# Delta stage: the chunk loops of VectorE, ScalarE and GpSimd written out

## What was changed

The argument `looped=False`, which TensorE already has, is given on the other three engines too, so their steps 1 to 12 are written out with constants for the chunk number. Nothing is changed in what an engine does or in which order.

```diff
@@ vector
-            pairs(dve, projections, averages, products, doublings, end, ORDER_DVE)
+            pairs(dve, projections, averages, products, doublings, end, ORDER_DVE, looped=False)
@@ scalar
-            pairs(act, projections, averages, products, doublings, end, ORDER_ACT)
+            pairs(act, projections, averages, products, doublings, end, ORDER_ACT, looped=False)
@@ gpsimd
-            pairs(pool, projections, averages, products, doublings, end, ORDER_POOL)
+            pairs(pool, projections, averages, products, doublings, end, ORDER_POOL, looped=False)
```

## The program it belongs to

```python
q = silu(short_conv(hidden_states @ Wq, conv_q))   # k, v, mix_inp alike
q = silu(q); k = silu(k)
...
o_d, S = delta_rule_chunkwise(q_d, k_d, v_d, beta_d)
ema_out, ema_state = ema_rule(v_d, gamma_d)
o = (1.0 - mix[..., None]) * o_d + mix[..., None] * ema_out
out = rms_norm(o, rms_w).reshape(b, l, H * dv) @ Wo
...
x = _layernorm(x + attn(x))
x = _layernorm(x + ffn(x))
```

## The kernel as it stood

| | before |
|---|---|
| median of 3 runs | 2663.51 us (2662.63 to 2665.82) |
| profiled execution | 2660.0 us, span 2658.2 us |
| instructions | 51470 |
| TensorE busy | 2427.8 us (91%) |
| VectorE busy | 1542.8 us (58%) |
| ScalarE busy | 1229.6 us (46%) |
| GpSimd busy | 1243.0 us (47%) |
| DMA queue of kind instruction, q8 | 60 packets, 0.98 MB |
| DMA queue of kind instruction, q14 | 34 packets, 0.28 MB |

### Its profile

How to read it: one execution, slowest core, us unless ns; L and a number is a source line. 1 busy time by engine, 2 the same in 40 slices (tenths; PEclk the granted TensorE clock), 3 DMA queues, 4 the chain that set the end, 5 groups by cost and what they waited for, 6 DMA issues and landing times.

```text
span 2658.2 us, 51470 instructions
## 1 busy us (share of the span) xinstructions
PE 2427.8 (91%) x15345; PEld 1960.5 (74%) x15345; DVE 1542.8 (58%) x4386; ACT 1229.6 (46%) x3278; POOL 1243.0 (47%) x1802
## 2 busy tenths in 40 slices
PE   4898888888785799999999999999999999999997
PEld 4787878778774477777777777777777777777776
DVE  3778878788861355545454554555555555555554
ACT  3555555555530244444444444444444444444443
POOL 1555564655541443434444343435444454544542
PEclk8899999999995799999999999999999999999999
DMA  3000000000004000000000000000000000000000
GB/s 88 1 5 9 5 9 5 5 9 5 9 9 166 5 1 0 0 0 0 0 0 0 0 0 0 0 1 9 9 12 8 12 8 12 8 8 12 8 12 9
DMA packets 28454, 30.41 MB, mean 11 GB/s; under 512 B 5353, under 2 KB 27207, under 8 KB 28359
## 3 DMA queue, kind: packets, MB, share of 16 engines
q1 hardware_dynamic: 26632, 28.88, 3.3%
q10 hardware_dynamic: 1728, 0.26, 0.1%
HBM read 20.75 MB, written 8.39 MB: 11 GB/s over the span
## 4 chain that ended last, share of the span: by engine, by line
PE 56%; ACT 3%; DVE 3%; issue 3%; POOL 1%; DVEq 0%; POOLq 0%; ACTq 0%
PE f_H L1334 11%; PE f_O L1281 9%; PE f_S L1259 7%; PE f_F L1235 6%; PE f_H L1348 6%; PE f_F L1236 6%; PE f_T L1269 5%; PE f_F L1245 2%; ACT L1580 2%; ACT f_E L1580 1%; DVE f_masked L1422 1%; PE f_H L1337 1%; PE f_T L1293 1%; PE f_H L1321 1%; PE f_H L1301 1%
## 5 line engine op out<-in xcount | busy, mean ns | idle before, releaser
L1334 PE MATMUL f_H<-f_zT,r_w 128*128 128x128 f32 x2560 | 309.8, 277 | 1.3 <-DVE r_uT L1480 0.8
L1334 PEld LDWEIGHTS f_H<-f_zT,r_w 128*128 128x128 f32 x2560 | 298.8, 193 | 1.7 <-DVE r_uT L1480 1.0
L1580 ACT ACTIVATE f_E<-f_masked,f_nmax 128x256 f32<-128x256 f32 x512 | 255.1, 499 | 85.3 <-DVE f_nmax L1422 83.9
L1259 PE MATMUL f_S<-f_kT,f_qT 64*128 64x256 f32 x1024 | 289.5, 405 | 0.7 <-issue 0.7
L1422 DVE CUSTOM_DVE_ANT_0 f_masked<-r_mask,f_S 128x256 f32<-128x256 f32 x512 | 194.6, 417 | 150.7 <-PE f_S L1259 136.8
L1433 DVE COPY f_ET<-f_T 128x512 f32<-128x512 f32 x256 | 176.1, 688 | 171.3 <-PE f_T L1269 171.2
L1281 PEld LDWEIGHTS f_O<-f_V,f_ET 128*128 128x128 f32 x2048 | 243.6, 192 | 22.8 <-issue 21.2
L1281 PE MATMUL f_O<-f_V,f_ET 128*128 128x64 f32 x2048 | 256.5, 273 | 1.1 <-DVE f_ET L1433 1.1
L1259 PEld LDWEIGHTS f_S<-f_kT,f_qT 64*128 64x128 f32 x1024 | 171.5, 187 | 106.4 <-issue 87.0
L1658 POOL TENSOR_TENSOR f_rn<-f_rf,r_nhalf 128x8 f32<-128x8 f32 x128 | 213.9, 1671 | 10.7
L1697 POOL TENSOR_SCALAR f_ve<-f_mv 128x1 f32<-128x1 f32 x64 | 15.1, 235 | 431.0 <-DVE f_mv L1463 431.0
(11 more groups left out here) (233 smaller groups left out, 5341.5 us busy)
## 6 DMA issues: line engine op xcount, KB each, us to landing
x_norm<-r_X SPq DMA_DIRECT2D x32, 128.0 KB, 1.7
f_xn<-x_norm SPq DMA_DIRECT2D x32, 128.0 KB, 2.1
out_dram<-f_y SPq DMA_DIRECT2D x32, 128.0 KB, 1.7
r_X<-in_x_dram SPq DMA_DIRECT2D x2, 1792.0 KB, 11.1
r_wqkv<-in_wqkv_dram SPq DMA_DIRECT2D x1, 3072.0 KB
r_w<-in_w_dram SPq DMA_DIRECT2D x2, 1364.0 KB, 11.5
r_rope<-in_rope_dram SPq DMA_DIRECT2D x1, 2048.0 KB
r_w<-in_w_dram SPq DMA_DIRECT2D x2, 640.0 KB
```

The source lines that it names most:

```text
L1259: mm = pe.matmul(bank[:, j * 256:(j + 1) * 256], qT[rows, c, :], kT[b][rows, c, :, :].rearrange("p a k -> p (a k)"), start=True, stop=True)
L1334: mm = pe.matmul(bank[:, i * W:(i + 1) * W], w1[:, l, k, cols], zT[:, k, :], start=(k == 0), stop=(k == 1))
L1580: e = act.activation(E[g % 2][:, j, :], masked[g % 2][:, j, :], ACT.Exp, scale=-1.0, bias=nmax[:, h:h + 1], accum_out=psum_e[:, head_of(g, ...
```

## Expected

The prediction took each 46 us Delta step as bound by a chain through the four engines, VectorE closest to its limit. With no gain counted and 1 us allowed against, it forecast 2664 us, range 2657 to 2672 us.

## Timing with the edit

Run time stayed within half a per cent, up by 0.23%.

The changed kernel takes 2667.04 us (median of 22 runs, 2661.31 to 2672.22), the kernel before in the same job 2660.59 us (22 runs, 2658.12 to 2665.82). The ratio is 1.0023, with a 95% interval of 1.0017 to 1.003: slower by 0.23%, some 6 us.

What follows compares the result with a forecast made beforehand.

Steps and rivals of the forecast that it cites:

- nothing gained, up to 1 us lost: Delta stage: no gain counted for removing register arithmetic and branches, 1 us against allowed for longer code of three engines.
- loops cost nothing in a step: Delta steps: last looped step 45.89 us, written-out one 45.92 us, so registers and branch cost nothing the step's chain shows.
- the long steps stay as they are: Eleven looped Delta steps: 4.9 us more than 11 x 45.92, mostly in single steps, cause unknown; if all the loops', 2658.6 us.
- longer code could cost 3.1 us in every second step: Delta steps, three engines' longer code: a 3.1 us hole in half the new steps, 18.6 us, 2682 us; slower: 0.18.

## Review

### Why the prediction held for the plain steps and missed the long ones

**The terms.** The kernel before is called looped here and the changed one unrolled. A step is one chunk of the Delta stage, 45.9 us when nothing disturbs it; its mark is VectorE's first write of a_r, and thirteen steps lie between the first and the fourteenth mark. Some steps are 1.6 or 3.1 us longer. A costly fall is a stretch of 3.4 or 6.8 us at half TensorE clock that begins 11.6 to 12.9 us behind the mark, after an idle stretch of TensorE of mostly 1.3 or 1.4 us; a harmless fall is one that begins 1.9 to 2.3 us behind the mark and costs nothing.

**Main cause.** The changed kernel is 0.23% slower (2667.04 against 2660.59 us) because TensorE's granted clock falls to half at the costly place in more of its steps. In the profiles of before and after, the falls at that place cost 6.4 and 12.8 us, and the thirteen steps together differ by 6.0 us. With ten extra matmuls in the idle stretch ahead of that place the unrolled and the looped kernel took the same time, at ratios of 0.9999 (0.999 to 1.0008) and 1.0000 (0.9991 to 1.0009) to the kernel before. With the extra matmuls kept out of the last steps, the unrolled kernel took 2658.41 us, 8.6 us less than without, and its thirteen steps 597.0 instead of 609.6 us.

**The number.** The prediction was 2664 us, 2657 to 2672, and 2667.04 us lies in it, but in part by luck. The prediction started from 2663.51 us, the median of the kernel before over 3 runs; over 22 runs beside the changed kernel it is 2660.59 us. With its terms (nothing gained, up to 1 us lost) on that base it would have been 2661 to 2662 us, and of the some 6 us that it lacked 2.9 us were hidden by a base that was that much too high. It gave 0.68 to a change within 0.2% and 0.18 to a slower kernel; at 0.23%, with an interval from 0.17 to 0.30%, the less likely one came, if narrowly.

**That loops cost nothing in a step: right.** The prediction compared the last looped step with the first one written out, 45.89 and 45.92 us, and counted no gain for registers and branches. Undisturbed steps of the unrolled kernel are 45.9 us; looped ones are 45.89 to 45.94 us and, behind a branch back, 45.96 to 46.00 us. That is 0.05 us a step on average, some half a microsecond in all, and the step that the prediction compared was one of the shorter ones. VectorE is busy for 37.8 of the 45.9 us and waits for ScalarE, GpSimd or TensorE in between; that the work of the sequencers hides in these waits fits with this, but wasn't tried by itself. The Trainium skill, on the page Runtime: NRT & Kernel Launch, section Instruction fetch mechanics, says that a taken branch to code that isn't at hand stalls the engine while it is fetched, and names it as a reason to unroll. The trace shows no such stall of any size: the steps behind a branch back have 0.06 us on average over the others.

**That the long steps stay as they are: wrong, and this is the step that failed.** The prediction saw that eleven looped steps (second to thirteenth mark) were 4.9 us longer than eleven plain ones, mostly in single steps up to 3.1 us too long, didn't know the cause, and carried this over unchanged. The granted clock of each step has the cause: in the kernel before, steps of 46 us without a fall have 1.00, one of 47.5 us has 0.96, and the longest one 0.93. The term should have read "falls of TensorE's clock, 1.6 or 3.1 us each, as many as the new timing brings". After the change the eleven steps have 10.9 us of it instead of 4.9 us. The median moved by 6.4 us, and the prediction allowed 0 to 1 us.

**That longer code could cost 3.1 us in every second step: the wrong mechanism, and three times too large a size.** The prediction gave this as its strongest way to a slower kernel, at 18.6 us. Long steps did become more frequent, but they go with the clock. The queue for instructions carries 20 packets more in the unrolled kernel (54 against 34), and still the same unrolled kernel with extra matmuls has steps of 45.9 us one after the other, at a clock of 1.00 and with 53 packets. The code of three engines written out, by itself, costs nothing in a step that can be seen.

**How the clock sets the time.** Within the unrolled kernel alone the runs with a mean clock of 0.969 took 2664.2 us and those with 0.967 took 2669.3 us (medians of 4 and 8 runs); within the looped kernel it is 2658.8 us at 0.970 and 2663.6 us at 0.966 (13 and 4 runs). The means of the two kernels are 0.9677 and 0.9691. By the slope within either kernel (1.3 us for 0.001 in the looped one, 2.9 us in the unrolled one) this difference of 0.0014 is worth, as an estimate, 2 to 4 of the 6.4 us. The rest fits with where the falls lie and not only how many there are: in the two profiles the thirteen steps have 30.7 us at half clock in the unrolled kernel and 23.9 us in the looped one, but 27.3 against 13.7 us of it in costly falls. That is read from one profile of each.

**Why the falls became more frequent: not settled.** The loops shifted TensorE's idle stretches by about 0.1 us. The one near the step's mark was 1.53 and 1.46 us by turns in the looped steps and is 1.42 us unrolled; the one that precedes the costly fall was 1.31 us in every other looped step and is 1.41 us in nearly all unrolled ones. Either shift could do it, or neither. It isn't the loop of VectorE alone: written out alone it gave a ratio of 1.0005 (0.9995 to 1.0015), where the whole change gave 1.0023 (1.0017 to 1.003). Those of ScalarE and GpSimd together gave 1.0011 (1.0002 to 1.0021), so they may carry most of it, and it is they that set the 1.31 us; both results together explain 1.0016 of 1.0023, within their intervals. Filling the idle stretch near the mark in the looped kernel was to make it 0.2 to 0.5% slower if harmless falls protect from costly ones, and gave 0.9997 (0.9988 to 1.0005); as it also shortened the later idle stretch, to 0.92 or 1.07 us, it neither shows nor refutes that. It does show that costly falls come behind a stretch as short as 0.92 us, so the 1.41 us aren't needed for one. What speaks for the protection: in the profiles of the four kernels without extra matmuls eight of these steps have a harmless fall, and in all eight the later idle stretch is down to 0.24 us or less and no costly fall follows in the same step. A clean test would set the length of one stretch and hold the other, and wasn't tried.

On the place of a fall the Trainium skill, page TensorE: Matmul & The Clock Gate, section Part 1: The HAM clock gate (the "warmup" mystery), says that what watches TensorE's activity runs freely and isn't restarted by a kernel, so that a change of clock comes at another place from run to run. What the trace shows goes with that: steps with the same idle stretches, 1.41 us long, are at a clock of 1.00 in one case and at 0.96 or 0.93 in the next, within one execution. The time of such a kernel varies from run to run too, from 2661.31 to 2672.22 us in 22 runs of the unrolled one; that a shift of 0.1 us is what changed the odds isn't shown.

### What to carry to other kernels

When a steady loop has single steps that are too long (here 47.5 and 49 us among steps of 46 us), look at the granted clock of exactly those steps before anything else, and carry them in the sum as a term of their own that any change of timing may double. Loops in the programs of three engines cost 0.05 us in a step of 46 us here; compare a looped step with a written-out one in the same trace before unrolling. Where the clock falls behind one short idle stretch of TensorE, a few extra matmuls there are a cheap test: here they took back 8.6 us in the unrolled kernel, though part of the gain in the steps was lost again in a tail that got slower. In the looped kernel the same matmuls gained nothing in all (2660.97 against 2660.58 us).

### What the runs showed of the hardware

- In the unrolled kernel TensorE's clock fell although no idle stretch in the step was longer than 1.43 us; in the 2.90 us ahead of one fall it was busy for 1.13 us. In the looped kernel with the stretch near the mark filled, it fell in four steps in which the longest idle stretch was 0.92 to 1.09 us.
- A fall of 3.4 us costs 1.6 us where TensorE holds the step, and nothing where VectorE is busy without a gap (3.30 of 3.30 us) and TensorE has idle time to make it up behind. With that idle time filled by extra matmuls, a fall at the same harmless place made the step 1.1 us longer in the unrolled kernel and 1.2 us in the looped one.
- Several costly falls stand in a row, step after step, and each of a row begins a little further behind its mark than the one before: at 12.60 and 12.88 us in the unrolled kernel, at 12.37, 12.56, 12.62 and 12.78 us in the looped one with the stretch near the mark filled.
- The end of the stage got slower in all four kernels with extra matmuls. From the fourteenth mark to the end of the Delta stage it was 96.7 us in the kernels before and after, and 100.5 to 102.2 us in the four, with a further 6.8 or 10.2 us at half clock that begin between 792 and 797 us. In two of these four the last steps have no extra matmuls, so these can't be what lengthens them. What it is wasn't tried.
